# Third edge pass of a graph network: the first filter product of each chunk issued twice

### Which function is being tuned?

```python
filt = ssp(edges @ W1 + b1)          # edges (50000, 64), W1 (64, 128), ssp(x) = softplus(x) - log 2
filt = ssp(filt @ W2 + b2)           # W2 (128, 128)
msgs = nodes[ends] * filt
return nodes.at[starts].add(msgs)
```

### Which lines change?

The product is issued twice with the same operands into the same bank. Both start the accumulation anew (`start=True`), so the bank holds the same values after the second as after the first. The semaphore is raised by the second alone.

```diff
@@ -1841,7 +1841,9 @@
                     if not early_chunk(k):
                         pe.wait_ge(soft1.sem, soft1.at(k - 1))
                     hold(pe, "pe")
-                    pe.matmul(ps[slot][:], w["W1"][:], att[:, slot, :], start=True, stop=True).then_inc(filtered.sem, 1)
+                    for i in range(2):
+                        mm = pe.matmul(ps[slot][:], w["W1"][:], att[:, slot, :], start=True, stop=True)
+                    mm.then_inc(filtered.sem, 1)
```

### What does the profiler show before the change?

The page is one execution under the profiler, slowest core; times in us unless marked ns, Lnnn a source line. Parts: engine busy times, 40 slices in busy tenths (PEclk is TensorE's granted clock), DMA queues, the critical chain, the costliest instruction groups (busy, mean ns, idle before and its releaser), DMA issues. The chain is left out here.

```text
span 6750.5 us, 115728 instructions
## 1 busy us (share of the span) xinstructions
PE 4686.1 (69%) x18917; PEld 3081.0 (46%) x18917; DVE 4865.4 (72%) x13184; ACT 3139.2 (47%) x7268; POOL 4027.7 (60%) x3943
## 2 busy tenths in 40 slices
PE   0999100099989988887887888799998888850000
PEld 0677100066656655555555666444445666640000
DVE  2899655488867768887887888777775555547777
ACT  0344333233345544443445777522225666644445
POOL 0777566477756647766774555544444666675554
PEclk9999555555555655555556777799995555555555
DMA  5555699844467768776777999655554555557776
GB/s 173 146 151 152 159 173 162 139 99 102 102 168 195 198 167 196 199 193 166 196 197 228 305 304 307 208 154 154 154 151 89 98 98 97 98 94 188 187 188 169
DMA packets 1204223, 1131.44 MB, mean 168 GB/s; under 512 B 142993, under 2 KB 921077, under 8 KB 1203454
## 3 DMA queue, kind: packets, MB, share of 16 engines
q1 hardware_dynamic: 575444, 588.66, 29.9%
q0 software_dynamic: 169344, 257.95, 23.6%
q10 hardware_dynamic: 459312, 283.66, 13.7%
HBM read 752.50 MB, written 391.32 MB: 169 GB/s over the span
## 5 line engine op out<-in xcount | busy, mean ns | idle before, releaser
L348 POOL DMA_INDIRECT gat<-t_h,pos_i x1176 | 1136.1, 966 | 588.7 <-issue 308.2
L1188 PE MATMUL ps<-gcn_w,scn 128*128 128x128 f32 x3136 | 1180.3, 479 | 116.1 <-DVE scn L1318 102.0
L1188 PEld LDWEIGHTS ps<-gcn_w,scn 128*128 128x128 f32 x3136 | 779.5, 304 | 343.2 <-issue 191.3
L1806 POOL DMA_INDIRECT t_acc<-dev,sidx x392 | 615.2, 1569 | 386.6 <-ACT dev L1946 263.3
L1256 ACT ACTIVATE res<-ps,ndst 128x128 f32<-128x128 f32 x1568 | 448.6, 370 | 507.0 <-PE ps L1190 506.5
L348 POOL DMA_INDIRECT gat<-t_res,pos_i x392 | 369.8, 943 | 384.3 <-PE ps L1647 259.0
L348 POOL DMA_INDIRECT gat<-t_x1e,dpt_i x392 | 370.0, 944 | 333.2 <-DVE lrg L1552 201.9
L348 POOL DMA_INDIRECT gat<-t_res,endp_i x392 | 369.9, 944 | 302.6 <-ACT ps L2116 202.7
L1318 DVE TENSOR_TENSOR_SCAN scn<-mask,scn,ps 128x512 f32<-128x512 f32 (+1 forms) x388 | 495.7, 1278 | 72.4 <-DVE ps L1314 68.8
L348 POOL DMA_INDIRECT gat<-t_agg,endp_i x392 | 381.1, 972 | 246.5 <-issue 111.5
L1166 PE MATMUL ps<-ident,sml 128*4 128x128 f32 x196 | 57.3, 395 | 655.8 <-DVE pos_i L1296 653.3
(11 more groups left out here) (285 smaller groups left out, 11655.0 us busy)
## 6 DMA issues: line engine op xcount, KB each, us to landing
t_h<-res ACTq DMA_DIRECT2D x392, 256.0 KB
lrg<-t_h SPq DMA_DIRECT2D x392, 256.0 KB
t_acc<-zer SPq DMA_DIRECT2D x294, 256.0 KB
brd<-r_ns SPq DMA_DIRECT2D x294, 256.0 KB
lrg<-t_acc SPq DMA_DIRECT2D x294, 256.0 KB, 5.0
lrg<-e_src SPq DMA_DIRECT2D x196, 256.0 KB, 7.5
t_res<-dev ACTq DMA_DIRECT2D x196, 256.0 KB
lrg<-t_res SPq DMA_DIRECT2D x196, 256.0 KB, 3.1
```

What stands on the lines that cost most here:

```text
L348: pool.indirect_dma_start(gat[:, c.lap, t, 0:width], None, table, bass.IndirectOffsetOnAxis(ap=index[:, at:at + 1], axis=0))\
L1188: pe.matmul(ps[4 + slot][:, t * P:(t + 1) * P], scn[:, slot, t * P:(t + 1) * P], gcn_w[:, l, :], start=True, stop=False)
L1806: pool.indirect_dma_start(t_acc[lane], bass.IndirectOffsetOnAxis(ap=sidx[:, at:at + 1], axis=0), summed_rows[:, k % RING, t, :], None, com ...
```

### What were the times without the change?

| | |
|---|---|
| time, median of 3 runs | 6759.48 us (6752.25 to 6766.51) |
| profiled execution, its own time | 6752.06 us |
| its span | 6750.5 us |
| PE busy over the span | 4686.1 us (69%) |
| DVE / ACT / POOL busy | 4865.4 us (72%) / 3139.2 us (47%) / 4027.7 us (60%) |
| mean granted TensorE clock | 0.65 of full speed |
| first filter product, first and last start in the trace | 5092.7 and 5991.6 us |
| one matmul of it (half a product), min / median / max | 591 / 1061 / 1222 ns |

### Did it help?

New time over old: 1.0263, so slower.

| | before | after |
|---|---|---|
| time, median | 6756.31 us (6752.25 to 6766.51, 4 runs) | 6944.41 us (6907.18 to 6947.59, 4 runs) |
| ratio | | 1.0263, 95% interval 1.0226 to 1.0300 |
| profiled execution, its own time | 6752.06 us | 6947.59 us |
| its span | 6750.5 us | 6944.9 us |
| mean granted clock over the span | 0.65 | 0.64 |

The ratio is estimated from the single runs; the two medians alone are 188 us apart, a ratio of 1.028.

A forecast was written before the change was run, and what follows sets the result against it. TensorE was taken to bound the edge pass, its pace set by the clock; chunks of 8.6 us against 9.4, over 98 chunks about 78 us less, gave 6685 us, 8 times in 10 between 6600 and 6860.

The forecast's parts named there:

- What the second product costs: Edge pass, TensorE's in-order stream: the added product is paid in full, about 1.7 us per cold chunk, 0.87 per fast one.
- the clock decides the pace of the pass: Edge pass: a chunk takes 10.17 us at the low clock, 6.37 at the high, held about 12% of the pass.
- the longer product would lift the clock in almost every cold chunk: First filter product, twice as long: more high clock, chunks of 8.6 us against 9.4, about 78 us less over 98.
- The price of the other side: Edge pass, clock rising no more often: 98 times 1.6 us more, near 6910 us; slower by over 0.2%: chance 0.27.
- The bound from GpSimd: Edge pass: GpSimd needs about 6.4 us a chunk, limiting the gain to 6570 us or so at constant high clock.

### Why was the prediction wrong?

**What the second product costs: right at the low clock, a little too high at the high one.** The forecast was that nothing could hide it, and that it would add about 1.7 us to a chunk at the low clock and 0.87 us at the high one. Low-clock chunks grew from between 10.1 and 10.2 us to between 11.8 and 11.9 us. High-clock ones grew from 6.3 or 6.4 us to 7.0 us, so by about 0.7 us.

**That the clock decides the pace of the pass: right.** At the high clock the changed kernel takes 7.0 us a chunk, less than the 9.2 us that a chunk of the kernel before took on average (894.7 us over 97 steps, the short ones at the end of the pass included).

**That the longer product would lift the clock in almost every cold chunk: this step failed.** It rested on one sight in the trace of before: the clock rose just after the merge of repeated starts and the filter product had run back to back, and the filter product was called the longest stretch of pure streaming in a chunk. That was read as "more columns of it, more rises". In the changed kernel the clock rose once in the pass, in the product of the 88th chunk of 98, where it had risen 11 times before. The merge was no shorter a stretch than the product (2.05 against 1.91 us at the low clock), and it runs over all 128 rows of the array, the product over 65. Every rise of before came 3.66 to 3.76 us after the start of a merge, as a single product was ending, and the one rise in the changed kernel came at the same place, with the second product hardly begun. So the added 65-row stretch brought no rise of its own. That its rows are the cause was shown with two kernels in which an extra product of the same length, from the same two tiles, stood ahead of the real one: with 65 rows the kernel took 6938.02 us, with 128 rows 6593.32 us, at clocks of 0.54 and 0.95 over the same 500 us. And when nothing but 63 rows of zeros was added to the operands of the changed kernel, its 6944.41 us became 6599.03 us.

**The price of the other side: right in kind, short in size.** If the clock rose as often as before, the product was to cost 1.6 us a chunk and the kernel to end near 6910 us. The kernel came to 6944.41 us, as the clock rose less often: the product then costs 1.7 us in nearly every chunk, and most of the gain of the old rises is lost too. Why the rises became rarer, and not only failed to become more frequent, stays open. The merge and the first product are as before and only come 1.7 us later in each chunk, which shifts them against the moments at which the clock rises; no run varies that shift alone.

**The main cause of the slowdown, 188 us between the medians and 194 us between the spans,** is the second product's own time at the low clock, which it did not lift: 98 chunks times 1.7 us are 167 us. The rest is the clock. Before, 11 rises each saved 6.0 us (two cold chunks of 10.15 us against the 7.9 and 6.4 us that a rise gave), 66 us in all. After, one long rise saved 37 us (nine chunks of 11.84 us against the 69.1 us that they took). That is 29 us less, and the sum of 196 us stands against 194 us.

**The bound from GpSimd: right.** With the clock up throughout, GpSimd's scatters were to hold the kernel at about 6570 us. Three kernels with the clock mostly high (the extra product over 128 rows, and the single and the doubled product padded to 128 rows) took 6592 to 6599 us, and GpSimd took 7.8 us a chunk in the one with the single padded product, with 0.3 us of waiting for rows to scatter behind the first.

On the two levels, the page "TensorE: Matmul & The Clock Gate" of the Trainium skill, section "Part 1: The HAM clock gate", says that the default state is throttled and that activity releases the throttle. This trace agrees as far as that goes, with 0.50 and 1.00 as its only levels. But TensorE was busy for 146 of 160 us in the changed kernel, more than the 142.59 of before, and its clock was lower, 0.50 against 0.56. Busy time alone did not say what would be granted. The same page, section "Why this matters for your kernels", says that one product over 32 rows takes as long as one over 128. The runs agree for 65 rows: the median matmul of 512 columns took 594 ns with 65 rows and 595 ns with 128, both read in the kernel with the extra 128-row product. So padding cost no time on the array here.

### What carries over to other kernels?

Where TensorE bounds a stage and the granted clock is at its low level there, look not only at its gaps but at how many of the array's rows its longest products fill. Here a product of 65 rows took the time of a full one, and doubling it did not bring the high clock more often (once in the pass, against 11 times). Padding the contraction to 128 rows with zeros is the cheap thing to try first (here 2.2% of the whole kernel for a product issued once); issuing work twice to keep the engine busy cost its full time where the clock did not answer, and gave nothing beyond the padding where it did (6599.03 us padded and doubled, 6592.22 us padded alone). And once the clock is up, look for the next engine: here GpSimd's scatters took 7.8 us a chunk, little less than the 9.2 us of a chunk before, and became the bound at once.

### What did the runs show of the hardware that was not expected?

- Rows of zeros in both operands of a matmul went with a higher granted clock, as rows of data did: 0.87 over 500 us of the pass and 6592.22 us with 63 such rows added to the single product, against 0.56 and 6741.48 us without. With two products the clock was 0.95 over the same stretch, whether the added rows held zeros or data.
- TensorE held the high clock through chunks of a kind that hardly ever brought it: in the changed kernel, whose doubled product is over 65 rows, the rise at 6103.9 us lasted 54.6 us and carried chunks of 7.0 us with the same waits of 0.97 to 1.07 us in them, while before each rise had lasted 10.2 us. Why the doubled product holds the clock although it hardly ever brings it was not tried.
- The rare long rises may be why single runs differ. The changed kernel took 6907.18 us in one of four runs and 6943 to 6948 us in the others, at a mean clock of 0.644 against 0.640 to 0.642. One more long rise, worth about 37 us, would fit, but no trace of that run exists. The kernel with the extra 65-row product, whose trace is of its fastest run (6914.66 us, the others 6936 to 6947), does show two long rises in it.
